# Router work at other slots, the result stored one chunk later, and the first pair's gates taken by TensorE products

### What does this kernel compute?

```
attn:  dt = clamp(softplus(xn Wdt' + bdt));  B = xn WB';  C = xn WC';  A = -exp(clamp(A_log))      # 16 states
       h  = exp(clamp(dt A)) h + dt B xn         # a scan over the sequence, h rescaled where its norm is over 20
       y  = sum_n h_n C_n + Dp xn
ffn:   scores = sigmoid(xn router'), 64 experts in 8 groups; 4 groups by the sum of their two best, then the 8 best
       experts of those; weights w = 2.5 * normalised scores
       out = sum_e w_e * relu(xn up_e)^2 down_e  +  relu(xn sup)^2 sdown     # experts 64 wide, shared part 256 wide
```

### What was edited?

- **Start.** After the two shared up products, 24 products that nobody reads (`IDLE_PRODUCTS`, 8 before, which stood behind the first gated pairs) and the first gated up product are put ahead of the transposes of the gates. Two products with the constant `pick` select, from the gates in `gate`, the rows of expert pairs 0 and 1 and spread them over the partitions; ACT writes `relu(U)` of those two pairs into the unused first gate buffer, and DVE multiplies. The first DMA of gate rows is left out, so the second comes first. The squares of the shared slots stand ahead of the first decay, and the fourth split of the up weights behind it.
- **Loop.** `relu` has three buffers instead of two. The router's steps lie at other slots: layer norm to logits one slot earlier, the first `max` of each group at slots 10 to 13 instead of 13 to 14.5, the two replacements at 15 and 16 instead of 17, the dt projection two slots later. The statistics of a chunk are taken at slot 30 two chunks ahead. The norm reduction moves from slot 5 to 7, the result's addition from 20 to 24.
- **Stores.** The store of a chunk's result is issued at state 2 of the second chunk after it, not at state 15 of the first.

```diff
...
     LAG = 3
+    RBUFS = 3
     ABUFS = 4
...
+        gate, pick = sb("gate", [E, CT]), sb("pick", [E, 2, P])
...
+        relu, act = sb("relu", [P, RBUFS, CT]), sb("act", [P, ABUFS, CT])
...
+        def relu_at(c, slot):
+            return relu[:, (c * SLOTS + slot) % RBUFS, :]
...
-        EARLY_ROWS, IDLE_PRODUCTS = 4, 8
+        EARLY_ROWS, IDLE_PRODUCTS = 4, 24
+        EARLY_SLOTS = SHP + 2
+        NORM_SLOTS = (14, 20, 28)
...
                     for i in range(SBUFS):
-                        gates_in(c, i)
-                        if EARLY_ROWS + i < BUFS:
-                            rows(c, EARLY_ROWS + i)
+                        if i:
+                            gates_in(c, i)
+                        else:
+                            sp.wait_ge(gate_stored, 16)
+                            alone(sp)
+                        if 0 < i and EARLY_ROWS + i - 1 < BUFS:
+                            rows(c, EARLY_ROWS + i - 1)
...
-                    if n == 0 and not last:
-                        x_next(c)
+                    if n == 9 and c < NCH - 2:
+                        x_next(c + 1)
...
-                    if n == 15:
-                        store_result(c - 1)
+                    if n == 2 and c > 1:
+                        store_result(c - 2)
...
+            for s in range(2):
+                g.tensor_scalar(pick[:, s, :].rearrange("r (i e) -> r i e", e=2),
+                                ident[0:E, s:s + E // 2 + 1:E // 2].unsqueeze(1).broadcast_to([E, I, 2]),
+                                0.0, None, ALU.add).then_inc(pick_ready, 1)
...
-                if slot == 12:
+                if slot == 11:
...
-                if slot == 18:
+                if slot == 17:
...
-                if slot == 2:
+                if slot == 1:
...
-                if slot == 11:
+                if slot == 13:
...
-                if slot == 13:
+                if slot == 15:
...
-                if slot:
+                if slot > (SHP if c == 0 else 0):
...
+                a.activation(act_at(c, slot), relu_at(c, slot), ACT.Square).then_inc(sq_done, 1)
...
+                    if first and slot == 2:
+                        split_up(3)
...
+            square(0, 0)
+            act_e.wait_ge(up_done, SHP + 1)
+            a.activation(gate_rows[:, 0, 0, :], U[0][:, :], ACT.Relu).then_inc(first_relu, 1)
             act_e.wait_ge(ct_done, 1)
             a.activation(gate[:, :], M[0:E, :], ACT.Copy).then_inc(gate_ready, 1)
             store_gate(0)
-            split_up(3)
+            square(0, 1)
+            act_e.wait_ge(up_done, SHP + 2)
+            a.activation(gate_rows[:, 0, 1, :], U[1][:, :], ACT.Relu).then_inc(first_relu, 1)
             decay_tanh(0, 0)
             decay_exp(0, 0)
...
-                if slot in (13, 13.5, 14, 14.5):
-                    k = int(2 * (slot - 13))
+                if slot in (10, 11, 12, 13):
+                    k = slot - 10
...
-                if slot == 17:
+                if slot in (15, 16):
                     ch.wait(True)
-                    for k in range(KB):
+                    for k in range(KB // 2) if slot == 15 else range(KB // 2, KB):
...
-                if slot in (19.5, 20):
-                    if slot == 19.5:
+                if slot in (18.5, 19.5):
+                    if slot == 18.5:
...
-                    dve.wait_ge(g_loaded[k // 2 % SBUFS], 16 * (k // 2 // SBUFS + 1))
+                    j = k // 2 % SBUFS
+                    dve.wait_ge(g_loaded[j], 16 * (k // 2 // SBUFS + (1 if j else 0)))
...
-                wait(dve, sq_done, c * SLOTS + slot - 1)
+                wait(dve, sq_done, c * SLOTS + slot + 1 - RBUFS)
...
+            def first_gated(s):
+                dve.wait_ge(first_relu, s + 1)
+                dve.wait_ge(selected, s + 1)
+                dve.wait_ge(sq_done, s + 1)
+                alone(dve)
+                v.tensor_tensor(relu_at(0, SHP + s), gate_rows[:, 0, s, :], (GR, M)[s][:, :], ALU.mult).then_inc(gated_done, 1)
...
-                    if slot > (SHP if first else 0):
+                    if slot > (EARLY_SLOTS if first else 0):
                         mul(c, slot - 1)
                     elif not first:
                         mul(c - 1, SLOTS - 1)
@@ -929,11 +963,20 @@
                         rest_sum(c - 1)
                     if slot % 2 == 0 and 1 <= n <= N:
                         ymul(c, n - 1)
-                    if slot == 5 and not first:
+                    if first and slot == 0:
+                        prep(1, -0.5)
+                        for s in range(2):
+                            first_gated(s)
+                    if slot == 7 and not first:
                         norms(c - 1)
-                    if not last:
-                        prep(c + 1, slot - 0.5)
-                    if slot == 20 and not first:
+                    if not last and (slot or first):
+                        if not (first and slot == 0):
+                            prep(c + 1, slot - 0.5)
+                    if slot == 30 and c < NCH - 2:
+                        assert chains["v"].n == DVE_PREP, chains["v"].n
+                        chains["v"] = Chain(dve, dve_prep, (c + 1) * DVE_PREP)
+                        prep(c + 2, -0.5)
+                    if slot == 24 and not first:
...
-                if slot == 4:
+                if slot == 3:
                     pe.wait_ge(xn_ready, pc + 1)
                     if pc > 0:
                         pe.wait_ge(gate_ready, pc)
+                    if pc == 1:
+                        wait_read(pe, 0, SHP + 1)
...
-                if slot == 10:
+                if slot == 12:
...
-                    wait_read(pe, c, slot - 2)
-                    if pair >= 0:
-                        w = slice(pair * P, (pair + 1) * P)
-                        three(U[slot % 2][:, :], up_hi[:, w], up_lo[:, w], par(c)).then_inc(up_done, 1)
+                    if slot >= (EARLY_SLOTS if first else SHP):
+                        gated_up(c, slot)
                     elif not first:
+                        wait_read(pe, c, slot - 2)
                         shared_up(c, slot)
-                    if first and slot == SHP + 1:
-                        for k in range(IDLE_PRODUCTS):
-                            mm(GR[:, :], up_hi[:, 0:P], x_hi[:, par(0)], start=True, stop=True)
+                    elif slot == SHP + 1:
+                        gated_up(c, slot)
+                        pe.wait_ge(gate_ready, 1)
+                        pe.wait_ge(pick_ready, 2)
+                        for s in range(2):
+                            mm((GR, M)[s][:, :], pick[:, s, :], gate[:, :], start=True, stop=True).then_inc(selected, 1)
...
-                    if slot > 2 * NB + 2 and slot % (2 * NB) == 4:
-                        norms(c, slot // (2 * NB) - 1)
+                    if slot in NORM_SLOTS:
+                        norms(c, NORM_SLOTS.index(slot))
...
+                    for k in range(IDLE_PRODUCTS):
+                        mm(GR[:, :], sup_hi[:, 0:P], x_hi[:, par(0)], start=True, stop=True)
+                    pe.wait_ge(up_split, 1)
+                    gated_up(0, SHP)
...
```

More of the change, by code:

```diff
@@ L124, in layer_program @@
         rest = sb("rest", [P, CT])
-        gate = sb("gate", [E, CT])
+        gate, pick = sb("gate", [E, CT]), sb("pick", [E, 2, P])
         xs, xn = sb("xs", [P, KB, D]), sb("xn", [P, KB, D])
@@ L141, in layer_program @@
         cc = sb("cc", [P, KB, E])
-        relu, act = sb("relu", [P, 2, CT]), sb("act", [P, ABUFS, CT])
+        relu, act = sb("relu", [P, RBUFS, CT]), sb("act", [P, ABUFS, CT])
         gate_rows = sb("gate_rows", [P, SBUFS, 2, CT])
@@ L224, in layer_program @@
             sem("ym_done"), sem("yacc_done"), sem("carry_done"), sem("hsq_done"), sem("norm_done"))
+        first_relu, selected, pick_ready = sem("first_relu"), sem("selected"), sem("pick_ready")
         first_pool, first_dve, root_ready, wroot_ready = (
@@ L271, in layer_program @@
         LEAD = 2
-        DVE_PREP = 10
+        DVE_PREP = 11
         TAKEN = -3.0e38
-        EARLY_ROWS, IDLE_PRODUCTS = 4, 8
+        EARLY_ROWS, IDLE_PRODUCTS = 4, 24
+        EARLY_SLOTS = SHP + 2
+        NORM_SLOTS = (14, 20, 28)
         POOL_PREP = 12
@@ L384, in transfers @@
                         gates_in(c, n - BUFS + SBUFS)
+                        if n == 9:
+                            x_next(c + 1)
                     for i in range(N - BUFS + SBUFS, N):
@@ L401, in transfers @@
                 gates_in(c, N - 1)
+                if last:
+                    store_result(c - 1)
             transfers(0, True, False)
@@ L649, in prep @@
                     a.activation(x_hi[:, par(pc)], M[:, :], ACT.Copy).then_inc(xhi_ready, 1)
-                if slot == 7:
+                if slot == 6:
                     act_e.wait_ge(lg_done, pc + 1)
@@ L653, in prep @@
```

(64 more changed lines are left out.)

### What does the profiler show before the change?

How to read it: one execution, slowest core, us unless ns; L and a number is a source line. 1 busy time by engine, 2 the same in 40 slices (tenths; PEclk the granted TensorE clock), 3 DMA queues, 4 the chain that set the end, 5 groups by cost and what they waited for, 6 DMA issues and landing times.

```text
span 534.1 us, 7858 instructions
## 1 busy us (share of the span) xinstructions
PE 490.1 (92%) x1676; PEld 276.7 (52%) x1676; DVE 480.8 (90%) x1142; ACT 455.2 (85%) x897; POOL 432.1 (81%) x408
## 2 busy tenths in 40 slices
PE   2389989999899989999899998999899998999996
PEld 1255445554456545564455544555455644555552
DVE  3759998999989999999989999899998999989995
ACT  3889898989889898898888988898988989879872
POOL 3689999886998789786997879987798969968760
PEclk9889999999999999999999999999999999999999
DMA  8979867997779987898779986798779978799951
GB/s 200 289 260 339 297 240 237 372 335 258 210 241 401 318 252 232 309 339 295 237 244 368 319 273 212 268 374 311 250 229 324 333 288 250 228 354 320 355 182 40
DMA packets 65648, 149.31 MB, mean 280 GB/s; under 512 B 14048, under 2 KB 31040, under 8 KB 65600
## 3 DMA queue, kind: packets, MB, share of 16 engines
q1 hardware_dynamic: 63728, 147.07, 81.9%
q10 hardware_dynamic: 1872, 1.75, 1.0%
HBM read 143.03 MB, written 5.77 MB: 279 GB/s over the span
## 4 chain that ended last, share of the span: by engine, by line
PE 50%; DVE 16%; issue 14%; POOL 13%; ACT 5%; DMA 1%; ACTq 0%; DVEq 0%; POOLq 0%
PE DN L1175 24%; PE U L1125 8%; PE U L1126 7%; PE U L1127 6%; DVE DC L952 3%; DVE g L833 3%; DVE relu L883 3%; DVE bc_rows L895 3%; POOL yacc L543 2%; POOL bc_rows L534 2%; POOL wroot L502 1%; ACT act L730 1%; PE GR L1182 1%; PE M L1166 1%; POOL cc L494 1%
## 5 line engine op out<-in xcount | busy, mean ns | idle before, releaser
L1175 PE MATMUL DN<-act,down 128*128 128x512 f32 x512 | 261.8, 593 | 1.8 <-ACT act L730 1.8
L730 ACT ACTIVATE act<-relu 128x512 f32<-128x512 f32 x272 | 169.6, 624 | 41.3 <-DVE relu L883 35.6
L543 POOL TENSOR_TENSOR yacc<-yacc,bc_rows 128x512 f32<-128x512 f32 x120 | 154.6, 1288 | 61.5 <-DVE bc_rows L895 60.7
L883 DVE SCALAR_TENSOR_TENSOR relu<-U,gate_rows 128x512 f32<-128x512 f32 x256 | 174.7, 683 | 26.4 <-PE U L1127 12.7
L1125 PE MATMUL U<-x_hi,up_hi 128*128 128x512 f32 x256 | 165.8, 648 | 16.0 <-DVE relu L883 15.9
L534 POOL TENSOR_TENSOR bc_rows<-dtx_all,bc_rows 128x512 f32<-128x512 f32 x128 | 164.4, 1287 | 2.7 <-DMA bc_rows<-bc_dram 2.0
L952 DVE TENSOR_TENSOR_SCAN DC<-DC,carry,bc_rows 128x512 f32<-128x512 f32 x96 | 123.0, 1281 | 0.0
L1175 PEld LDWEIGHTS DN<-act,down 128*128 128x128 f32 x512 | 95.2, 188 | 28.2 <-ACT act L730 6.3
L1127 PE MATMUL U<-x_hi,up_lo 128*128 128x512 f32 x256 | 101.4, 396 | 0.0
L1126 PE MATMUL U<-x_lo,up_hi 128*128 128x512 f32 x256 | 101.3, 396 | 0.0
L700 ACT ACTIVATE DC<-dt_all,a 128x512 f32<-128x512 f32 x128 | 88.5, 691 | 13.0 <-DVE bc_rows L895 4.2
(11 more groups left out here) (159 smaller groups left out, 442.6 us busy)
## 6 DMA issues: line engine op xcount, KB each, us to landing
bc_rows<-bc_dram SPq DMA_DIRECT2D x128, 512.0 KB, 5.7
gate_rows<-gate_dram SPq DMA_DIRECT2D x128, 512.0 KB, 5.7
xs<-in_L_attn_x SPq DMA_DIRECT2D x8, 256.0 KB, 5.2
down<-in_L_ffn_down_w SPq DMA_DIRECT2D x8, 256.0 KB, 4.9
xr<-in_L_attn_x SPq DMA_DIRECT2D x8, 256.0 KB, 9.5
rest_kept_dram<-rest SPq DMA_DIRECT2D x8, 256.0 KB, 6.2
out<-res SPq DMA_DIRECT2D x8, 256.0 KB, 4.3
dtx_all<-in_L_ffn_up_w SPq DMA_DIRECT2D x3, 512.0 KB, 5.9
```

Of the source, the lines that this page charges most:

```text
L543: g.tensor_tensor(yacc[:, c % 2, :], yacc[:, c % 2, :], c_rows[:, (c * N + n) % BUFS, :], ALU.add).then_inc(yacc_done, 1)
L730: a.activation(act_at(c, slot), relu[:, slot % 2, :], ACT.Square).then_inc(sq_done, 1)
L883: v.scalar_tensor_tensor(out=relu[:, slot % 2, :], in0=U[slot % 2][:, :], scalar=0.0, in1=gate_rows[:, k // 2 % SBUFS, slot % 2, :], op0=A ...
L1175: mm(DN[:, :], w, act_at(c, slot), start=slot == 0, stop=slot == SLOTS - 1).then_inc(down_done, 1)
```

### How long did it take before?

| what | value |
|---|---|
| median of 3 executions | 537.68 us (535.93 to 538.29) |
| the profiled execution | 535.93 us, its span 534.1 us |
| busy share: PE, DVE, ACT, POOL | 92%, 90%, 85%, 81% |
| weight loads of PE (overlap its products) | 52% |
| DMA | 149.31 MB, 280 GB/s mean |
| chain that ended last: PE, DVE, issue, POOL, ACT | 50%, 16%, 14%, 13%, 5% |
| granted TensorE clock from 20 to 34 us | 0.63 of full speed |
| granted TensorE clock in the stretches before and behind | 1.00 |

### What happened to the run time?

New time over old: 0.9907, so faster.

| | median | executions |
|---|---|---|
| before | 536.92 us | four from 535.93 to 536.27, one at 536.92, and four from 537.68 to 538.29 |
| after | 532.85 us | 528.54, 528.73, and seven from 532.66 to 533.08 |

The ratio is 0.9907, 95% interval 0.9885 to 0.9928: faster by 0.9%, 4.07 us by the medians. After has two times 4.2 us apart. The execution traced first (528.54 us, span 526.8) is one of the two short ones, and a later trace of the same kernel (532.94 us, span 531.2) is one of the long ones; both are needed. Of before only the shortest execution (535.93 us) was traced, so what the ones near 538 lose, and where, is not known.

The account below looks back on a forecast made before the run. The prediction took the order of first steps to bound the start and DVE to be the loop's nearest limit; 2.7 us from the start plus 4 from the loop, 6.7 off 537.68, gave 531 us, range 524.5 to 536.5.

Parts of the forecast that it names:

- The start's term: Start: first two gated multiplications end near 31 us, the third comes near 36 instead of 38.73; about 2.7 us gained.
- the loop's term: Loop: third relu buffer removes most of DVE's 5.1 us for ACT, spread router a quarter of 12.7; counted 4 us.
- the later store and the statistics two chunks ahead: Store and loop: they move work without removing any and count as nothing.
- the nearest limit: Loop: DVE, 60.32 us busy in a stretch of 64, PE at 61.54 with pauses mostly put down to DVE.
- the next limit: Start: second gate row's DMA, issued near 30.9, landing near 35.5, so the third multiplication comes near 36 us.
- The idle products: Start: 24 idle products fill PE's wait for the gates, should keep its clock up and save some tenths.
- The case against: 24 low-clock products delay transposes some 2 us, new slots cost 0.6 us in seven chunks: about 541 us; slower 0.10.

### Why the prediction came out as it did

The forecast was 531 us, 6.7 us below the 537.68 known then: 2.7 from the start and 4 from the loop. Measured were 532.85 us, 4.07 us below the 536.92 of more executions. The direction, and the loop as a source of gain, were right. The start's term was wrong for most executions, and the two parts of the loop's term were added where they don't add. That the sum still came near is partly luck: in the long execution that was traced the loop gave 1.6 us more than forecast and the start 5.1 us less.

**The main cause of the gain is the loop: a chunk takes 61.89 us instead of 62.81, 5.6 us over six chunks, and it needs the third relu buffer and the new order of the loop's steps together.** Four kernels show it, by the distance between the weight sums of successive chunks: 62.81 us with neither, 62.75 with the third buffer alone, 62.78 with the new order and two buffers, 61.90 with both and the old start. The kernel with the third buffer alone took as long as before (ratio 0.999). The changed kernel with two buffers took 539.13 us, since its start was late: its first weight sum came at 79.4 us instead of 75.7. The new order is more than the router's steps: the later store and the statistics two chunks ahead, which the forecast counted as nothing, and the moved norms and additions are in it too, and no run takes one of them back, so which of the moves the gain needs stays open.

**The loop's term, 4 us, measured 5.6, and its make-up was wrong.** The forecast saw DVE as the nearest limit and PE's pauses as mostly due to it. The busy times that it named for this don't show that, but PE's waits of before do (14.0 us for DVE's `relu` from 40 to 534 us, the next cause 1.8). The forecast took the third buffer as worth most of the 5.1 us that DVE waits for ACT's squares, and the spread order as worth a quarter of the 12.7 us that it waits for PE. The first wait did vanish with the buffer alone, but DVE then waited 6.3 us instead of 3.1 for POOL's masked weights and 6.4 instead of 4.0 at issue, and the chunk stayed as long. With the moved steps alone the router's chain through POOL hardly holds DVE (its wait there fell to 0.3 us), but DVE then waits 9.6 us for ACT's squares, mostly 1.2 to 1.6 us per chunk behind ACT's table loads, because it may not overwrite a buffer that isn't squared yet. With both, the wait for the squares is gone and the one for PE's gated products is 2.2 us instead of 12.7, while 3.4 us for POOL stay. That neither part is worth anything alone is shown by the four distances; that each uncovers a wait that the other takes away is read from the waits.

**The start's term, a gain of 2.7 us, failed as a step.** The forecast took the DMA of the second gate row as the next limit, so that the third multiplication would come at 36 us instead of 38.73 and carry nearly all of the gain to the end. The first pair did come 6.3 us earlier (29.33 instead of 35.63) and was done at 30.88, where the forecast had it near 31. The third multiplication came at 38.44, and not the DMA held it: in DVE's order it now stands behind the next chunk's low half, which the change itself had moved a slot ahead (before, it ran behind the third multiplication, at 40.47). That step waited 3.07 us for the high half, which ACT makes behind the layer norm and the postponed split of the weights. In a short execution 1.9 us of the start's gain are left at the first weight sum (73.8 against 75.7 us). In the long one that was traced, of the kind of seven of the first nine, the first weight sum stands at 78.1, 2.4 us later than in the traced execution of before. There, 2.4 lost at the start, 5.6 gained in the loop and 0.3 lost behind it make the 2.9 us between the spans of 531.2 and 534.1. The median's 4.07 are larger, since the traced execution of before, 535.93 us, lies 1 us under its median.

**What the traced long execution loses is mostly a wait between DVE and POOL that the forecast didn't look for.** In the first chunk the router's bias (`sfc`), which reads two tiles of SBUF, took 0.43 us in the short execution, where it started 0.11 us ahead of POOL's next instruction. In the long execution it came 1.56 us later, just behind the start of a POOL product of 1.28 us that the 2.60 us split of the up weights followed, and took 3.96. With that split two slots later none of five executions came near 533, and the median was 531.08 instead of 533.0 us on the same chip, so part of the loss goes with the split. How much is not separated: `sfc` was still held there, for 2.56 us, by two shorter POOL instructions, and it had started 1.1 us earlier, for which the edit comes too late. Why DVE is later is read from the traces only: TensorE's clock stood at half from 34 to 40 us in the traced long execution and at full in the short one, after pauses of 2.92 and 2.89 us. It seems not to be so in every long one: two of them have a mean granted clock of 0.996, next to the 0.997 of the short ones, and six us at half the clock would take some 0.6% off (an estimate, 3 of 531 us). What decides which of the two times an execution takes stays open. With the old start under the new loop the median was 530.73 us, at a ratio to before of 0.9896 (0.987 to 0.9922) against 0.9907 (0.9885 to 0.9928) for the whole change; so no gain of the new start shows in the medians.

The Trainium skill, SBUF — State Buffer, section Who interferes with whom, states that a DVE instruction with two SBUF inputs contends with a GpSimd instruction that reads SBUF, and that the port pair which the two engines share is an exclusive lock. The trace agrees on the contention (3.96 us against 0.43, while the multiplication of `U` in PSUM by a gate row in SBUF keeps 0.67 to 0.69 beside the same POOL work), and shows that the blocked one can also lose to the POOL instruction after that.

**The idle products** were put at some tenths of a us. With 8 instead of 24 the granted clock from 20 to 34 us was 0.67 instead of 1.00 and the first weight sum came 1.6 us later, in the shorter executions; the median, 533.03 us, hardly moved. The case against, that 24 products at the low clock hold the gates back, didn't occur in any traced execution of the changed kernel: they ended at 24.5 us in the short and 24.9 us in the long execution, ahead of the gates' transposes at 26.59 and 26.63.

**The moved steps also cost.** `sfc`, one slot earlier, takes 1.04 us in every later chunk where it took 0.42, since POOL is at work beside it: about 0.6 us of DVE's time per chunk that the 61.89 already contains. The case against had put 0.6 us per chunk on the new slots; a cost of that size is there, and the shorter waits outweigh it.

### What carries over to other kernels?

Where two changes each take away one of several waits of about the same length, try all four combinations: alone, each may be worth nothing, and a change tested alone would have been thrown out here. Measure a loop and its start apart, by an instruction that runs once per iteration; the sum of the two hid a loss at the start behind a gain in the loop. An instruction of DVE that reads two SBUF tiles had best not stand where it only happens to miss GpSimd's SBUF instructions: here the longest of them, put behind an addition that waits for DVE, no longer held it, but two shorter ones still did.

### What did the runs show of the hardware?

The DVE instruction of two SBUF inputs, 128x256 in float32, took 0.42 us where POOL stood idle as it began, 1.04 beside one POOL instruction, 2.56 across two of 1.30 us, and 3.96 across one of 1.28 and one of 2.60. Where POOL's next instruction followed at once, it mattered when the DVE instruction came. In three traces it came 0.16, 0.25 and 0.27 us after a POOL instruction had begun, and lost to the next one as well. In five it came 0.42 to 1.12 us after, and went ahead of the next one, which then took 1.47 or 1.48 us instead of 1.27 to 1.30. No run tells why. And a pause of TensorE of the same length (2.92 and 2.89 us) was followed by half the clock in one execution and by the full clock in another.
